# F0's convolution product split into odd and even nodes, and the node differences moved from GpSimd to VectorE

## The chip, the cores and the metric

The kernel runs on one core of a Trainium2 chip. The metric is the device time of one execution in microseconds (us), the median of three runs. The engines are named PE (TensorE), DVE (VectorE), ACT (ScalarE), POOL (GpSimd) and SP (SyncE, which issues nearly all DMAs).

## The reference

For 32 graphs of 256 nodes with 128 features, one layer computes three things from x and adds them up in a gated unit:

```python
h = relu(bn1(conv1d(xc, conv1_w)))            # 1 tap
h = bn2(conv1d(h, conv2_w, pad=8))            # 17 taps along the nodes
x_conv = relu(h + xc).T
s = x @ w_se.T + b_se                         # 3 numbers per node
A = exp(-squared_distances(s)) * mask
x_nmp = A @ relu(x @ w_msg.T + b_msg)
gi, gh = [x_conv, x_nmp] @ w_ih.T + b_ih, x @ w_hh.T + b_hh
r, z = sigmoid(gi_r + gh_r), sigmoid(gi_z + gh_z)
y = (1 - z) * tanh(gi_n + r * gh_n) + z * x
out = layernorm(x + y)
```

## The kernel before, in words

The 32 graphs are worked through in four groups of eight, each 2,048 columns wide (features on the partitions, nodes and graphs in the columns) and cut into four chunks of 512. A group has two stages. `gru_stage(g)` runs the gates chunk by chunk (k = 0 to 3) and, between them, `conv1`, the messages and the operands of the next group. `mix_stage(g)` runs the 17-tap convolution, the distances, the exponentials with their mask and the gathering products. Each engine has its own queue, written out by hand as a list of calls; semaphores tie the queues together. Stages run as mix 0, then gru g and mix g+1 for g = 0 to 2 in a loop, then gru 3.

The 17-tap convolution is not done tap by tap. The nodes are dealt into four phases, and nine products (`PRODUCTS`, n = 0 to 8, on operand slots H3, D2, D3, E1, F0, E3, F1, F2, F3) of sums and differences of phases with sums of taps give the four output phases. Every product is done three times, for the high and low parts of operand and weight (`three`: high by high, high by low, low by high). Slots E1, E3, F1, F2 and F3 (the keys of `THIRD`) are split once more into odd and even nodes. Their product is done by `halves`, with two 256-column results, and `third(g, i)` does one more 256-column product with pair sums of taps, which ACT copies out of PSUM and DVE adds to both halves. F0 (n = 4) is not split: `taps` does 5 taps of 512 columns, three times each, 15 products, from `V_hi` and `V_lo`.

Operands of the E and F slots are made a chunk at a time. `late_differences_e` and `late_differences_f` (DVE) make the E and F differences. `third_rows` (POOL, L1159) makes the differences of neighbouring nodes of F1, F2 and F3, two instructions per chunk. `late_hi`, `late_hi_f` (ACT) write the high parts, `late_lo`, `f0_lo`, `late_lo_f` (DVE) the low ones. Chunks 0 and 1 are made in the gru stage, 2 and 3 at the start of the mix stage.

The layer norm of the group before runs in the mix stage as well: per chunk k `norm_stats` (four statistics), `norm_mean` (four aggregates; releases POOL), `chunk_rstd` on POOL (an add at L1109 and a power at L1111 on 4 numbers per partition), `norm_shift` (DVE, waits for the power), and `normalise_rows` (ACT).

DVE's list of the mix stage, in the part that matters, is: differences of chunks 2 and 3, low parts of E and F0, `residual(3)`, masks 0 to 2 with `norm_stats` 0 and 1, `base(0)`, mask 3, `norm_mean` 0 and 1, `norm_stats(2)`, `base(2)`, `norm_stats(3)`, `base(1)`, `norm_mean` 2 and 3, `sums_lo(0)`, `base(3)`, `late_lo_f` twice, `norm_shift` 0 and 1, masks 4 and 5, `conv_sum(0)`, `norm_shift` 2 and 3, mask 6, `sums_lo(1)`, `add_third(0)`, `conv_lo(0)`, mask 7, `add_f1`, `conv_sum(1)`, `add_third(1)`, `conv_lo(1)`, `sums_lo(2)`, and the rest of phases 2 and 3.

PE needs from this list: low parts of the thirds before `third`; `sums_lo(p)` (semaphore `m_ready`) before the gathering product of the next pair of graphs (`gather(2)`, `gather(4)`, `gather(6)`), because both use the same PSUM bank; `add_third(0)` and `add_third(1)` (`copy_ready` 5 and 6) before the products F2 and F3; `c_ready` 4 (four times `conv_lo`) before the gates. At the end of the gru stage, product H3 of the mix stage waits for `residual(2)`, which frees its bank.

Of the kernel before, what the change touches and what calls it, by code (L numbers as in the profile page):

```python
# [17 lines left out]
ALU = mybir.AluOpType  # L18
# [31 lines left out]
NE, NV, NT, NTE = 3, 1, 5, 2  # L50
THIRD = {7: 0, 8: 1, 4: 2, 5: 3, 6: 4}
# [36 lines left out]
def build(nc, xt_d, xn_d, adj_d, first_d, wsm_d, wcv_d, idn_d, bmsg_d, out_d):  # L88
    with ExitStack() as ctx:  # L89
# [15 lines left out]
        V_hi, V_lo = sb("V_hi", [P, NV, SL], F32R), sb("V_lo", [P, NV, SL], F32R)  # L105
        T_hi, T_lo = sb("T_hi", [P, NT, 3 * HS], F32R), sb("T_lo", [P, NT, 3 * HS], F32R)
# [11 lines left out]
        c_hi, c_lo = sb("c_hi", [P, C], F32R), sb("c_lo", [P, C], F32R)  # L118
# [83 lines left out]
        f0hi_ready, f0_ready = sem("f0hi_ready"), sem("f0_ready")  # L202
        f_step, f1_kept, f1_added = sem("f_step"), sem("f1_kept"), sem("f1_added")
# [43 lines left out]
        def whole(t, s):  # L247
            return t[:, s, :] if s < NE else t[:, s - F0, :]
# [7 lines left out]
        def tap_pairs(f):  # L256
            return taps[:, 0:TAPS - 1, :].rearrange("p (s two k) o -> p s two k o", two=2, k=4)[:, :, :, f]

# [141 lines left out]
        def _(pe):  # L400
# [91 lines left out]
            def third(g, i):  # L492

                n = (3, 5, 6, 7, 8)[i]
                if i == NTE + 1:
                    pe.wait_ge(tw_ready, 2)
                bank = by_node(dist_bank[(0, 1, 1, 0, 0)[i]][:, CH // 2 * (i == 4):CH // 2 * (i == 4) + CH // 2])
# [22 lines left out]
            def taps(n, at, out):  # L520

                slot, f, extra = PRODUCTS[n]
                for t in at:
                    w = 4 * t if t == TG else (4 * t + f if f < 4 else TAPS + TG * (f - 4) + t)
                    if slot in THIRD:
                        vh, vl = (v[:, THIRD[slot], GB * t:GB * t + CH] for v in (T_hi, T_lo))
                    else:
                        vh, vl = (whole(v, slot)[:, GB * t:GB * t + CH]
                                  for v in ((ec_hi, ec_lo) if slot < NE else (V_hi, V_lo)))
# [4 lines left out]
            def conv2(g, n, first):  # L534
# [23 lines left out]
                if n >= 6 and not first:  # L558
# [40 lines left out]
            def mix_stage(g, first):  # L599
                for n in range(NP):  # L600
# [26 lines left out]
                    elif n == 5:  # L627
# [5 lines left out]
                        third(g, 2)  # L633

            def gates(g, k, last):
# [130 lines left out]
        def _(act):  # L766
# [70 lines left out]
            def slot_high(slot, src, done, n):  # L837

                act.wait_ge(done, n)
                dst = T_hi[:, THIRD[slot], 0:SL] if slot in THIRD else whole(V_hi, slot)  # L840
                nc.scalar.activation(dst, src, ACT.Copy).then_inc(slot_hi, 1)

            def late_hi(g, k):
# [3 lines left out]
                nc.scalar.activation(woven_two(V_hi[:, :, :], k), paired_two(late_slots(k, 4, 5)), ACT.Copy).then_inc(f0hi_ready, 1)  # L847

            def keep_thirds(g):

                act.wait_ge(third_done, 5 * g - 1)
# [3 lines left out]
            def keep_f1(g):  # L855

                act.wait_ge(third_done, 5 * g)
                act.wait_ge(t_step, 4 * g + 4)
                nc.scalar.activation(hn[:, 1, 0:CH // 2], dist_bank[1][:, 0:CH // 2], ACT.Copy,
                                     scale=v(SC2)).then_inc(f1_kept, 1)  # L860

            def late_hi_f(g, k):

                act.wait_ge(third_ready, 4 * g + k - 3)
                nc.scalar.activation(woven_two(T_hi[:, NTE:, 0:SL], k), paired_two(late_slots(k, 5, 8)), ACT.Copy)
# [14 lines left out]
            def pre(g, i):  # L880

                act.wait_ge(third_done, 5 * g - 4 + i)
# [11 lines left out]
            def relu2(g, c):  # L894
                act.wait_ge(t_ready, 4 * g + c + 1)
                nc.scalar.activation(phase(c_hi[:, :], c), grid(inner(c)), ACT.Relu).then_inc(chi_ready, 1)
# [9 lines left out]
            def mix_stage(g, first):  # L906
                if first:
# [29 lines left out]
                    relu2(g, 0)  # L937
# [10 lines left out]
                    pair_taps_hi()  # L948
# [4 lines left out]
                    sums_hi(g, 3)  # L953
                    return
# [25 lines left out]
                relu2(g, 0)  # L980
                keep_f1(g)
                normalise_rows(g - 1, 1)
                normalise_rows(g - 1, 2)
                relu2(g, 1)
                sums_hi(g, 2)
                normalise_rows(g - 1, 3)
                relu2(g, 2)
                sums_hi(g, 3)
                relu2(g, 3)

# [65 lines left out]
            def pair_taps_hi():  # L1056
                act.wait_ge(tsum_ready, 2)
                for f in (1, 2, 3):
# [713 lines left out]
```

## Time and profile before

| | |
|---|---|
| median of 3 runs | 288.44 us (288.43 to 289.11) |
| profiled execution, its own time | 288.87 us |
| its span, first to last instruction | 287.1 us |
| mean granted TensorE clock | 0.993 of full speed |
| DMA | 27.24 MB moved, 95 GB/s on average |

Times in the rows are counted from the start of the span. One turn of the loop takes 66.6 us; the rows below are from its middle turn (155.65 to 222.29 us) and the end of the gru stage ahead of it. A PE record lasts longer than the distance to the next one, since products are pipelined: the cost of a product is read from start to start. On DVE, too, the next instruction starts some 0.09 us ahead of the end of the one before.

### The profile page before, as it was taken

To read this page: it belongs to the slowest core of one execution; us is meant where nothing else is said; L and a number is where in the kernel's file an instruction comes from. 1 tells how busy PE (TensorE), PEld (TensorE's weight loads), DVE (VectorE), ACT (ScalarE), POOL (GpSimd) and SP (SyncE) were. 2 spreads that over 40 slices of the span, in tenths; PEclk is the share of its full clock that TensorE was granted. 3 is DMA by queue.
4 is the path that set the end of the run, shared out by engine and by line. 5 is a ranking of instruction groups with operands and counts; after the bars stand their busy time and mean duration, and the time that the engine had idled before them with its cause. 6 is when DMAs were issued, how large, how long until landed. Compare 5 with 4: busy or idle time off the path is not lost.

```text
span 287.1 us, 5026 instructions
## 1 busy us (share of the span) xinstructions
PE 279.2 (97%) x1502; PEld 235.1 (82%) x1502; DVE 248.9 (87%) x661; ACT 205.5 (72%) x472; POOL 59.1 (21%) x82
## 2 busy tenths in 40 slices
PE   8999999999999999999999999999999999999991
PEld 5787787888887889888888889988888798988881
DVE  2699999979999999759999999849999999836795
ACT  2897856698874949778885749868895776934363
POOL 2000006402202172002202245004200437000124
PEclk9999999999999999999999999999999999999997
DMA  7602451271114221562203040382211040260003
GB/s 240 245 2 74 147 178 43 89 253 38 61 38 113 73 73 41 151 251 73 73 37 110 2 144 37 126 275 74 73 37 37 0 146 1 110 183 0 36 3 110
DMA packets 12257, 27.24 MB, mean 95 GB/s; under 512 B 1362, under 2 KB 2132, under 8 KB 12116
## 3 DMA queue, kind: packets, MB, share of 16 engines
q1 hardware_dynamic: 11956, 26.03, 26.7%
q10 hardware_dynamic: 288, 1.05, 1.1%
q8 instruction: 6, 0.10, 0.1%
q14 instruction: 7, 0.06, 0.1%
HBM read 22.88 MB, written 4.19 MB: 94 GB/s over the span
## 4 chain that ended last, share of the span: by engine, by line
PE 92%; DVE 4%; issue 1%; ACT 1%; POOL 1%; POOLq 0%; DVEq 0%
PE bank L402 90%; PE bank L681 2%; DVE first L1454 1%; PE bank L456 1%; DVE xr L1671 0%; DVE xr L1676 0%; ACT hn L1025 0%; DVE first L1460 0%; POOL first L1111 0%; POOLq L89 0%; DVE xn L1467 0%; DVE hn L1482 0%; DVE hn L1662 0%; POOL first L1182 0%; ACT z L1020 0%
## 5 line engine op out<-in xcount | busy, mean ns | idle before, releaser
L402 PE MATMUL bank<-x_hi,w_hl 128*128 128x512 f32 (+1 forms) x122 | 44.6, 406 | 0.0
L402 PE MATMUL bank<-c_hi,w_hl 128*128 128x512 f32 (+1 forms) x98 | 35.2, 387 | 0.0
L1163 POOL TENSOR_TENSOR EF<-EF 128x198 f32<-128x198 f32 x12 | 7.9, 657 | 121.9 <-DVE EF L1340 121.9
L402 PE MATMUL bank<-T_hi,cw_hi 128*128 128x256 f32 (+1 forms) x87 | 28.6, 329 | 0.0
L402 PE MATMUL bank<-m_hi,w_hl 128*128 128x512 f32 (+1 forms) x74 | 27.0, 384 | 0.0
L402 PE MATMUL bank<-T_lo,cw_hi 128*128 128x256 f32 (+1 forms) x87 | 26.9, 309 | 0.0
L402 PEld LDWEIGHTS bank<-x_hi,w_hl 128*128 128x128 f32 x122 | 23.0, 188 | 4.6
L402 PE MATMUL bank<-T_hi,cw_lo 128*128 128x256 f32 (+1 forms) x87 | 26.7, 307 | 0.0
L402 PE MATMUL bank<-x_lo,w_hl 128*128 128x512 f32 (+1 forms) x61 | 23.9, 391 | 0.0
L402 PE MATMUL bank<-ec_hi,cw_hi 128*128 128x512 f32 x56 | 23.3, 416 | 0.0
L1653 DVE SCALAR_TENSOR_TENSOR hn<-xr,hn 128x512 f32<-128x512 f32 x15 | 12.5, 830 | 12.4 <-ACT hn L1011 12.4
L1010 ACT ACTIVATE xr<-bank,vec 128x512 f32<-128x512 f32 x16 | 11.0, 688 | 16.7 <-PE bank L402 16.7
L402 PE MATMUL bank<-ec_hi,cw_lo 128*128 128x512 f32 x56 | 22.1, 394 | 0.0
L402 PE MATMUL bank<-ec_lo,cw_hi 128*128 128x512 f32 x56 | 21.9, 391 | 0.0
L402 PEld LDWEIGHTS bank<-c_hi,w_hl 128*128 128x128 f32 x98 | 18.4, 188 | 3.9
L1109 POOL TENSOR_TENSOR first<-first,pconst 128x4 f32<-128x4 f32 x15 | 8.8, 587 | 56.1 <-DVE first L1460 56.1
L878 ACT ACTIVATE bank<-bank 128x512 f32<-128x512 f32 x18 | 10.3, 589 | 13.5 <-PE bank L402 9.1
L902 ACT ACTIVATE xn<-xn,first 128x128 f32<-128x128 f32 x48 | 19.4, 489 | 0.0
L402 PE MATMUL bank<-c_lo,w_hl 128*128 128x512 f32 (+1 forms) x49 | 18.9, 386 | 0.0
L1111 POOL TENSOR_TENSOR first<-first,pconst 128x4 f32<-128x4 f32 x15 | 18.4, 1227 | 1.2
L402 PE MATMUL bank<-first,xr 128*128 128x132 f32 x128 | 18.1, 281 | 0.0
L402 PEld LDWEIGHTS bank<-first,xr 128*128 128x128 f32 x128 | 16.9, 196 | 0.5 <-issue 0.2
(184 smaller groups left out, 836.7 us busy)
## 6 DMA issues: line engine op xcount, KB each, us to landing
adj<-adj_dram SPq DMA_DIRECT2D x16, 512.0 KB, 5.2
x<-xt_dram SPq DMA_DIRECT2D x16, 256.0 KB, 3.2
xn<-xn_dram SPq DMA_DIRECT2D x16, 256.0 KB, 4.8
out_dram<-xn SPq DMA_DIRECT2D x15, 256.0 KB, 2.1
xr<-xt_dram SPq DMA_DIRECT2D x12, 256.0 KB, 3.5
xn<-wcv_dram SPq DMA_DIRECT2D x1, 1024.0 KB, 7.5
xr<-xt_dram ACTq DMA_DIRECT2D x1, 768.0 KB, 6.0
EF<-wsm_dram SPq DMA_DIRECT2D x1, 512.0 KB, 3.4
```

The source lines that it names most:

```text
L402: return nc.tensor.matmul(out, lhs, rhs, start=start, stop=stop, skip_group_check=True)
L456: last = nc.tensor.transpose(lr_bank[:, i * N + mb * P:i * N + (mb + 1) * P], f32(U[:, i, mb]).rearrange("p b k -> p (b k)"), idn[:, :])
L681: turned = nc.tensor.transpose(turn_bank[k][:, j * P:(j + 1) * P], r[:, k % 2, j * P:(j + 1) * P], idn[:, :])
L878: nc.scalar.activation(side_bank[side][:, :], shared_bank[:, :], ACT.Copy).then_inc(copy_ready, 1)
L902: last = nc.scalar.activation(xn[:, n, :], xn[:, n, :], ACT.Identity, bias=shift[:, k, n - NB * k:n - NB * k + 1], scale=rstd[:, n:n + 1])
L1010: nc.scalar.activation(r[:, k % 2, :], r_bank[:, :], ACT.Tanh, bias=v(BR), scale=0.5).then_inc(r_ready, 1)
L1109: nc.gpsimd.tensor_tensor(dst, src, eps.broadcast_to(shape), ALU.add).then_inc(eps_added, 1)
L1111: return nc.gpsimd.tensor_tensor(dst, dst, pconst[:, 2:3].broadcast_to(shape), ALU.pow)
L1163: nc.gpsimd.tensor_tensor(next_diff(k), even[:, :, 2:], odd[:, :, 0:HQ - 2], ALU.subtract).then_inc(odd_step, 1)
L1454: last = nc.vector.bn_stats(stats[:, NB * k + j, :], node_rows(k)[:, j, :])
L1653: STT(hk, rk, 1.0, hk, ALU.add, ALU.mult).then_inc(gated_ready, 1)
```

## The change

F0 becomes a split slot like F1 to F3 (`NT` 6, `THIRD[3] = 5`): its product is done by `halves` (5 taps, 256 columns) at the same place of PE's list, and `third(g, 5)` (three taps, 256 columns) is added after `third(g, 2)`. The result of `third(g, 5)` is copied out by ACT (`keep_odd(g, 0)`) and added to output phase 0 by DVE (`add_f0`), so phase 0 is finished after phase 1. `V_hi`, `V_lo`, `f0_lo` and the F0 part of `late_hi` go; `late_hi_f` and `late_lo_f` take four slots (544 and 264 columns in place of 408 and 198). The two node differences of a chunk go from POOL to DVE (`next_differences`, `own_differences`). PE waits for `vc_ready` (all of `late_lo_f`) ahead of F0 rather than after E3, so `late_lo_f` of chunks 2 and 3 moves up in DVE's list. `norm_shift` and `norm_mean` change places. The c operands share the memory of T's tail. `pair_taps_hi` moves to the end of ACT's first mix stage.

```diff
-NE, NV, NT, NTE = 3, 1, 5, 2
-THIRD = {7: 0, 8: 1, 4: 2, 5: 3, 6: 4}
+NE, NT, NTE = 3, 6, 2
+THIRD = {7: 0, 8: 1, 4: 2, 5: 3, 6: 4, 3: 5}
...
                 elif n == 4:
-                    pe.wait_ge(f0_ready, 4 * g)
+                    pe.wait_ge(vc_ready, 4 * g)
...
-                if n >= 6 and not first:
+                if n in PHASES and not first:
                     halves(n, extra, side_bank[PHASES.index(n) % 2])
...
                         third(g, 2)
+                        pe.wait_ge(exp_ready, 8 * g + 7)
+                        third(g, 5)
...
+                if k == 0:
+                    pe.wait_ge(m_ready, 4 * g + 3)
                 part(in_bank, IMN, mk, start=True)
...
-            def third_rows(g, k):
-                pool.wait_ge(f_step, 4 * g + k + 1)
...
+            def next_differences(g, k):
+                dve.wait_ge(f_step, 4 * g + k - 3)
+                even, odd = node_halves(k)
+                TT(next_diff(k), even[:, :, 2:], odd[:, :, 0:HQ - 2], ALU.subtract).then_inc(odd_step, 1)
+
+            def own_differences(g, k):
+                dve.wait_ge(odd_step, 4 * g + k - 3)
+                even, odd = node_halves(k)
+                TT(even, even, odd, ALU.subtract).then_inc(third_ready, 1)
...
+            def add_f0(g):
+                dve.wait_ge(odd_kept, 2 * g)
+                dve.wait_ge(t_ready, 4 * g + 1)
+                add_odd(0, CH // 2).then_inc(f0_added, 1)
...
                 late_differences_f(g, 2)
+                next_differences(g, 2)
                 late_differences(3)
+                own_differences(g, 2)
                 late_lo(g, 2)
                 late_lo(g, 3)
-                f0_lo(g, 2)
-                f0_lo(g, 3)
+                next_differences(g, 3)
                 residual(prev, NC - 1)
+                own_differences(g, 3)
...
                 mask(g, 2)
-                norm_stats(prev, 1)
+                late_lo_f(g, 2)
+                late_lo_f(g, 3)
                 base(g, 0, first)
+                mask(g, 3)
+                norm_stats(prev, 1)
                 stats_done(1)
-                mask(g, 3)
+                sums_lo(g, 0)
                 norm_mean(0)
                 norm_mean(1)
+                base(g, 2, first)
+                base(g, 1, first)
                 norm_stats(prev, 2)
-                base(g, 2, first)
+                base(g, 3, first)
+                mask(g, 4)
+                norm_shift(prev, 0)
+                norm_shift(prev, 1)
                 norm_stats(prev, 3)
...
                 add_third(g, 0)
-                conv_lo(g, 0)
+                norm_mean(2)
+                norm_mean(3)
                 mask(g, 7)
                 add_f1(g)
                 conv_sum(g, 1, first)
                 add_third(g, 1)
-                conv_lo(g, 1)
+                conv_lo(g, 1, 1)
+                add_f0(g)
+                norm_shift(prev, 2)
+                norm_shift(prev, 3)
                 sums_lo(g, 2)
+                conv_lo(g, 0, 2)
```

## Rows read from the trace of the kernel before

**Rows 1.** The page's first part: busy time of each engine over the span.

```profile
PE 279.2 (97%) x1502; PEld 235.1 (82%) x1502; DVE 248.9 (87%) x661; ACT 205.5 (72%) x472; POOL 59.1 (21%) x82
```

**Rows 2.** All waits of PE: who released it, total us, times, longest.

```profile
PE bank L402 <- DVE m_hi L1205: 1.3, 1, 1.3
PE bank L402 <- DVE xr L1497: 0.8, 1, 0.8
```

**Rows 3.** Windows: one turn; the mix stage up to `sums_lo(2)`. Busy us per engine.

```profile
155.65:222.29 66.64, 66.64 (x375) 57.02 (x374) 59.85 (x167) 51.10 (x122) 15.08 (x16) 1.00 0.27 94
155.31:182.77 27.46, 27.46 (x180) 24.07 (x178) 26.51 (x83) 21.30 (x49) 10.49 (x12) 1.00 0.22 79
```

**Rows 4.** Timeline of PE: start us, duration, line, operation; middle turn.

```profile
151.48 0.50 PE L402 MATMUL bank<-ec_hi,cw_hi 128*128 128x512 f32 x1
...
167.97 0.59 PE L402 MATMUL bank<-V_hi,cw_hi 128*128 128x512 f32 x1
...
171.74 0.51 PE L402 MATMUL bank<-m_hi 32*128 32x256 f32 x8
172.18 1.13 PE L402 MATMUL bank<-z,msg 128*128 128x256 f32 x4
...
174.13 0.28 PE L402 MATMUL bank<-T_lo,cw_hi 128*128 128x256 f32 x1
...
175.32 0.28 PE L402 MATMUL bank<-T_hi,cw_lo 128*128 128x256 f32 x1
...
182.12 0.29 PE L402 MATMUL bank<-T_hi,cw_hi 128*128 128x256 f32 x1
...
183.60 1.10 PE L402 MATMUL bank<-z,msg 128*128 128x256 f32 x4
```

**Rows 5.** Lines by form, DVE: shapes, count, then total busy us, mean ns.

```profile
L1345 DVE TENSOR_TENSOR EF<-EF 128x132 f32<-128x132 f32 x12 | 7.7, 638 | 0.0
L1362 DVE TENSOR_TENSOR T_lo<-EF,T_hi 128x408 fp32r<-128x408 f32 x12 | 7.1, 591 | 0.0
L1300 DVE TENSOR_TENSOR ec_lo<-EF,ec_hi 128x272 fp32r<-128x272 f32 x16 | 7.0, 447 | 0.0
L1330 DVE TENSOR_TENSOR EF<-H 128x272 f32<-128x272 f32 x12 | 6.6, 550 | 0.0
L1352 DVE TENSOR_TENSOR T_lo<-EF,T_hi 128x272 fp32r<-128x272 f32 x12 | 6.6, 549 | 0.0
L1344 DVE TENSOR_TENSOR EF<-EF 128x136 f32<-128x136 f32 x12 | 3.6, 303 | 0.4
L1324 DVE TENSOR_TENSOR T_lo<-EF,T_hi 128x544 fp32r<-128x544 f32 x5 | 3.6, 720 | 0.0
```

**Rows 6.** Timeline of DVE, middle turn: residual, mask 0, statistics, means, mask 5, `conv_sum(0)`, `sums_lo(2)`.

```profile
150.74 0.69 DVE L1448 SCALAR_TENSOR_TENSOR xn<-xn,bank 128x512 f32<-128x512 f32 x1
...
162.62 0.69 DVE L1414 TENSOR_TENSOR z<-z,adj 128x512 f32<-128x512 f32 x1
...
169.07 0.86 DVE L1454 BATCH_NORM_STATS2 first<-xn 128x6 f32<-128x128 f32 x4
...
170.66 0.64 DVE L1460 BATCH_NORM_AGGREGATE first<-first 128x2 f32<-128x6 f32 x8
...
174.70 0.68 DVE L1414 TENSOR_TENSOR xr<-xr,adj 128x512 f32<-128x512 f32 x1
175.30 0.74 DVE L1433 SCALAR_TENSOR_TENSOR H<-bank,vec,H 128x512 f32<-128x512 f32 x1
...
182.77 0.68 DVE L1419 TENSOR_TENSOR m_lo<-bank,m_hi 128x512 fp32r<-128x512 f32 x1
```

**Rows 7.** Timeline of POOL, middle turn: power of chunk 2, add and power of chunk 3.

```profile
171.40 1.01 POOL L1111 TENSOR_TENSOR first<-first,pconst 128x4 f32<-128x4 f32 x1
172.38 1.71 POOL L1109 TENSOR_TENSOR first<-first,pconst 128x4 f32<-128x4 f32 x1
174.17 2.08 POOL L1111 TENSOR_TENSOR first<-first,pconst 128x4 f32<-128x4 f32 x1
```

**Rows 8.** Timeline of ACT, middle turn: `sums_hi(0)`.

```profile
168.36 0.60 ACT L825 ACTIVATE T_hi<-bank 128x512 fp32r<-128x512 f32 x1
```

More of the change, by code:

```diff
@@ L839, in slot_high @@
                 act.wait_ge(done, n)
-                dst = T_hi[:, THIRD[slot], 0:SL] if slot in THIRD else whole(V_hi, slot)
-                nc.scalar.activation(dst, src, ACT.Copy).then_inc(slot_hi, 1)
+                nc.scalar.activation(T_hi[:, THIRD[slot], 0:SL], src, ACT.Copy).then_inc(slot_hi, 1)
             def late_hi(g, k):
@@ L892, in half, with relu2 @@
                                      scale=v(SC2)).then_inc(p_ready, 1)
-            def relu2(g, c):
+            def relu2(g, c, first=False):
                 act.wait_ge(t_ready, 4 * g + c + 1)
+                if c == 0 and not first:
+                    act.wait_ge(f0_added, g)
                 nc.scalar.activation(phase(c_hi[:, :], c), grid(inner(c)), ACT.Relu).then_inc(chi_ready, 1)
@@ L947, in mix_stage @@
                     split_x(0, 1, True)
-                    pair_taps_hi()
                     relu2(g, 2)
@@ L953, in mix_stage @@
                     sums_hi(g, 3)
+                    pair_taps_hi()
                     return
@@ L1057, in pair_taps_hi @@
                 act.wait_ge(tsum_ready, 2)
-                for f in (1, 2, 3):
-                    last = nc.scalar.activation(tw_hi[:, 2 * f + 2:2 * f + 4, :], tap_pairs(f)[:, :, 0], ACT.Copy)
+                for f in range(4):
+                    last = nc.scalar.activation(pair_taps(tw_hi, f), tap_pairs(f)[:, :, 0], ACT.Copy)
                 last.then_inc(twhi_ready, 1)
@@ L1146, in _ @@
             pool.wait_ge(cw_ready, NP)
-            for f in (1, 2, 3):
+            for f in range(4):
                 step(tap_pairs(f)[:, :, 0], tap_pairs(f)[:, :, 0], tap_pairs(f)[:, :, 1], ALU.add)
@@ L1321, in slot_low @@
                 dve.wait_ge(slot_hi, n)
-                dst, hi = ((t[:, THIRD[slot], 0:SL] for t in (T_lo, T_hi)) if slot in THIRD
-                           else (whole(t, slot) for t in (V_lo, V_hi)))
+                dst, hi = (t[:, THIRD[slot], 0:SL] for t in (T_lo, T_hi))
                 TT(dst, src, f32(hi), ALU.subtract).then_inc(slot_lo, 1)
@@ L1345, in late_differences_f, with node_halves @@
                 TT(out[:, :, 1, 0:HQ // 2 - 1], even[:, :, 1:], odd[:, :, 0:HQ // 2 - 1], ALU.subtract).then_inc(ef_ready, 1)
+            def node_halves(k):
+                return (late_slots(k, 4, 8)[:, :, h * HQ:(h + 1) * HQ] for h in range(2))
+            def next_differences(g, k):
[6 more added lines that the diff above has]
+                TT(even, even, odd, ALU.subtract).then_inc(third_ready, 1)
             def late_lo(g, k):
@@ L1567, in mix_stage @@
                     setup_tap_lo(2, 9).then_inc(cw_ready, 1)
-                    conv_lo(g, 0)
+                    conv_lo(g, 0, 1)
                     sums_lo(g, 1)
@@ L1575, in mix_stage @@
                     split_x(0, 0, True)
-                    conv_lo(g, 1)
+                    conv_lo(g, 1, 2)
                     conv_sum(g, 2, first)
```

115 lines of the change are left out of this document (48 added, 67 removed).

## Prediction

> **What bounds the kernel now.** I read the page's shares of busy time first, then the waits of PE, then windows, then the timelines of PE, DVE, POOL and ACT in the loop's middle turn. PE is busy for 97% of the span [rows 1], and the whole list of its waits holds two, one at the start and one at the end [rows 2]. In a turn of the loop it is busy for all 66.64 us [rows 3]. So the time is that of PE's list: a product less is time won, as long as every semaphore that PE asks for is already there. That condition is nearly used up. Between 155.31 and 182.77 us DVE is busy for 26.51 of 27.46 us [rows 3], and its results arrive just in time: `residual(2)` starts at 150.74, ends at 151.43, and H3, which waits for it, starts at 151.48; `sums_lo(2)` ends at 183.45, and `gather(6)` starts at 183.60 [rows 4, 6]. DVE is a second bound, with a slack of some 0.1 us at two places.
>
> **PE's part.** F0 takes from 167.97 to 171.74, 3.77 us for 15 products of 512 columns. In a run of 256-column products the starts at 174.13 and 175.32 are ten products apart: 0.119 us each [rows 4]. The new F0 has 15 in `halves` and 9 in `third(g, 5)`, 24 x 0.119 = 2.86 us. Fifteen full products at twice 0.119 are 3.57, and the other 0.20 of the 3.77 is the entry behind a gathering product, which stays. Saved: 0.71 us a turn, between 0.6 and 0.91 (no entry cost). The new waits of PE are met: `vc_ready` is there at about 167.0 (below) for a product at 167.97; weights 6 are some 4 us old when `third(g, 5)` comes; the extra `m_ready` 3 ahead of the gates is already demanded by `gather(6)`.
>
> **DVE's part, start of the mix stage.** POOL's node differences cost DVE time today: L1345 takes 638 ns for 132 elements where its neighbour L1344 takes 303 for 136; L1330 and L1352 take 550 and 549 on average where L1300, of the same size, takes 447 [rows 5]. Per turn that is 4 x 0.335, and 12/3 x 0.10 twice; two of the four L1345 and all of the other two excesses fall into the mix stage: 0.67 + 0.41 + 0.41 = 1.49 us go with POOL's work. Two `f0_lo` go too, about L1344's size, 0.21 us from start to start: 0.42. Added are four differences of 264 to 272 elements; the trace has none on DVE, and by L1300 they are 0.36 each from start to start, 1.43 in all (bounds: 0.21 by L1344, 0.55 by L1345 if its 638 were its own). Net 0.5 us earlier: mask 0 moves from 162.62 [rows 6] to about 162.1.
>
> From there I add up the new order, with 0.60 us for a 512-column instruction (174.70 to 175.30) and 0.77 for four statistics [rows 6]. `late_lo_f` grows from 408 to 544 columns (591 to 720 ns [rows 5]) and from 198 to 264 (some 0.06 more by the same slope): 0.98 us for a chunk. Two masks, statistics, a mask, 1.96 for two chunks (done about 167.0), `base(0)`, mask 3, statistics: `sums_lo(0)` could start at 168.7, but `sums_hi(0)` on ACT, which doesn't move, ends at 168.96 [rows 8]. So 169.0, and the means of chunks 0 and 1 start at X = 169.6. `gather(2)`, at 172.18 - 1.8 since `third(g, 5)` comes only later, finds `m_ready` 1 in time.
>
> **The step that decides: `norm_shift(1)`.** After X come means (0.55), `base(2)`, `base(1)`, statistics, `base(3)`, mask 4; `norm_shift(1)` could run at X + 3.8. It waits for POOL's power of chunk 1, and before the change it stood several microseconds further from its means. POOL starts its first power 0.74 us after the means start (170.66 to 171.40 [rows 6, 7]). What happens when it asks while DVE runs instruction after instruction with both inputs in SBUF is in rows 7: the add asked at 172.38, when four `late_lo_f` instructions followed one another, took 1.71 us; the power asked at 174.17, within mask 4, took 2.08 us, and 1.01 before its end is 175.24, when mask 5 made way for `conv_sum(0)` at 175.30 [rows 6]. It got in neither between the four nor between the two masks. So now: the power of chunk 0 asks at X + 0.74, inside `base(2)`, gets in after `base(1)` at X + 1.7, ends at X + 2.75; the add of chunk 1 asks inside `base(3)` (from X + 2.5), gets in after mask 4 at X + 3.7; 0.2 of add and 1.01 of power end at X + 5.0. DVE stands for 1.2 us at `norm_shift(1)`. Behind it in the queue are `norm_stats(3)`, masks 5 and 6, `conv_sum(0)`, both `sums_lo`, both thirds' additions: everything PE waits for.
>
> The Trainium skill, page "SBUF — State Buffer", section "Who interferes with whom", says that a VectorE instruction with two SBUF inputs and a GpSimd instruction that reads SBUF exclude one another, and that the second to be issued is held until the first has finished. By that the power of chunk 0 would get in after `base(2)` alone, the wait of 1.2 us would be nothing, and the sum would be that of the first rival; rows 7 show a longer hold, and I go by them.
>
> **From there to PE.** `norm_shift(1)` at 174.6, statistics with their wait 0.97, mask 5, `conv_sum(0)`, mask 6: `sums_lo(1)` from 177.5 to 178.2, just in time for `gather(4)`. Then `add_third(0)`, means, mask 7, `add_f1`, `conv_sum(1)` (0.6 + 0.55 + 1.2 + 0.74, and 0.27 for two waits on its own results) and `add_third(1)`, done at 182.2. PE wants F3 at 182.12 - 0.71 = 181.4 and waits 0.8. `conv_lo(1)`, `add_f0` (0.60, in place of `conv_lo(0)`, which now comes later), two shifts 0.2: `sums_lo(2)` from 183.5 to 184.2, and `gather(6)` starts at 184.25 instead of 183.60: 0.65 us later, although PE's own list is 0.71 shorter. Behind that nothing more is late: the gates ask for `c_ready` 4 six microseconds after `gather(6)`, and DVE needs about 4.7 from `sums_lo(2)` on.
>
> At the end of the gru stage the longer `late_lo_f` of chunks 0 and 1 stands ahead of `residual(2)`: 2 x 0.19 = 0.38, of which some 0.2 is slack there or made up by the shorter `late_hi`. H3 starts 0.2 later (bounds 0 and 0.38). Of the gru stage the rest is even: four differences added, POOL's hindrance gone. In the first mix stage `pair_taps_hi` and the four low parts on POOL move beside the first gates; worth at most 0.3 us once, taken as nothing, since the loads of xn behind them have some 3 us to spare. ACT does 0.2 us less and 0.55 more a turn and is busy for 51.10 of 66.64 [rows 3], which hides it; without that cover it would be 0.35 a turn.
>
> **Sum.** 3 turns x (0.65 + 0.2) = +2.55 us. The profiled execution took 288.87, so 291.4 by its own time; it lies 0.43 above the median, so 291.0 against 288.44.
>
> **Rivals.**
>
> 1. POOL's power gets in after `base(2)`, as the page has it, or as POOL's wider differences did between two DVE instructions (the excess of L1330 and L1352 [rows 5] is DVE waiting for them). Then it ends at X + 2.1, the add at 2.4, and the second power starts just ahead of `base(3)`: no wait at `norm_shift(1)`. `add_third(1)` is done at 181.0, `sums_lo(2)` at 183.0, `gather(6)` at 183.08, 0.52 earlier; with the 0.2 at H3 that is -0.32 a turn: 287.5. It decides against me if the wait at `norm_shift(1)` is under 0.3 us. Against it: six waits of the small instructions in three turns, of which rows 7 show two, none ending early. Chance 0.22.
> 2. DVE keeps up everywhere, and the whole 0.71 a turn is won: 286.3. For it: POOL's hindrance gone, 1.49 in the mix stage. Against: it is eaten by the four differences, and slack is 0.1. Chance 0.08.
> 3. The differences cost 0.55 each, as L1345 does, because that is the price of their form and not of POOL: then 0.67 of relief is missing and 0.8 is added in each mix stage, 1.4 a turn: 295. Against it: L1344 has the same form at 303. Chance 0.07.
> 4. `norm_shift(1)` waits for 0.3 to 0.8 us, one hold of the two: 288.3 to 289.9. Chance 0.08.
>
> **Numbers.** My own forecast, a wait of 0.9 to 1.3 us and 289.9 to 292.3, has 0.55. The predicted time is 291.0. The range 287.2 to 292.3 takes in rivals 1 and 4 and leaves out 2 and 3 and a little more. A difference of 0.3% (0.87 us) is about what a measurement of this kernel can tell from no change. Faster than 287.57: rival 2 and just over half of rival 1, 0.21. Within 0.3%: the rest of rival 1 and half of 4, and a little of mine, 0.16. Slower: 0.63.
>
> **What would show it.** In the profile after: F0 and its third in about 2.9 us without gaps; L1345's successor at 0.30 and no POOL rows ahead of the means; in the waits, DVE's `norm_shift` waiting for POOL's power some 1.2 us in each of three turns; PE with new waits, for `add_third(1)` ahead of F3 and for `sums_lo(2)` ahead of `gather(6)`, and a smaller one at H3. I am wrong if `norm_shift(1)` finds its power done, or if PE has no waits in the loop.

## The result and the profile after

The changed kernel takes 290.02 us (median of 14 runs, 289.39 to 292.09), the kernel before 288.70 beside it (14 runs, 288.38 to 289.78): ratio 1.0041, 95% interval 1.0026 to 1.0057. It is slower by 0.4%, which is a little more than the 0.3% that can be told from no change. The profiled execution took 289.83 us with a span of 287.7, against 288.87 and 287.1 before: of about 1.0 us between them 0.6 lie in the span and the rest outside it. This pair is closer than the medians (1.32 us), mainly because this execution of the changed kernel came 0.43 us sooner to the first product H3 (13.76 against 14.19); what that hides is told at the end of this section.

The busy shares of the page, which answer to [rows 1]:

```profile
PE 277.8 (97%) x1529; PEld 235.3 (82%) x1529; DVE 250.3 (87%) x676; ACT 209.6 (73%) x464; POOL 34.8 (12%) x60
```

PE has 1.4 us less to do, and DVE 1.4 us more; POOL has lost two fifths. So PE had less to do, and the time went up all the same. The waits of PE, against the two of [rows 2] (who released it, total us, times, longest):

```profile
PE bank L406 <- DVE m_lo L1432: 1.6, 4, 0.5
PE bank L406 <- DVE m_hi L1202: 1.3, 1, 1.3
PE bank L406 <- DVE xr L1510: 0.7, 1, 0.7
PE bank L406 <- DMA xr<-xt_dram: 0.2, 1, 0.2
```

The last three lie outside the loop. The first is new: `m_lo` is what `sums_lo` writes, and it is waited for at `gather(6)`, once in the first group and once in each of three turns. Windows of one turn, and of its mix stage up to `gather(6)` (the second window of [rows 3] ends earlier, at `sums_lo(2)`), against [rows 3] (busy us of PE, PEld, DVE, ACT and POOL, granted clock, DMA share, GB/s):

```profile
150.31:217.07 66.76, 66.33 (x383) 57.22 (x382) 60.56 (x172) 52.42 (x118) 5.45 (x8) 1.00 0.27 94
155.53:183.88 28.35, 28.01 (x197) 25.29 (x195) 27.31 (x89) 20.81 (x44) 5.45 (x8) 1.00 0.20 73
```

A turn, from one `turn(2)` to the next, is 66.76 here and 66.80 in the turn before it; in the kernel before both are about 66.62. That is 0.16 us a turn more. PE's timeline of the middle turn, against [rows 4], shows where:

```profile
150.31 0.60 PE L688 MATMUL bank<-idn,xr 128*128 128x128 f32 x4
150.75 1.11 PE L406 MATMUL bank<-first,xr 128*128 128x132 f32 x8
151.95 0.50 PE L406 MATMUL bank<-ec_hi,cw_hi 128*128 128x512 f32 x1
...
168.45 0.47 PE L406 MATMUL bank<-TC_hi,cw_hi 128*128 128x256 f32 x1
...
170.93 1.13 PE L406 MATMUL bank<-z,msg 128*128 128x256 f32 x4
...
183.26 0.28 PE L406 MATMUL bank<-TC_hi,cw_lo 128*128 128x256 f32 x1
183.88 0.89 PE L406 MATMUL bank<-z,msg 128*128 128x256 f32 x3 [0.34 <-DVE m_lo L1432]
```

F0's halves start at 168.45, 16.50 behind H3 as before (16.49), and `gather(2)` comes 2.48 later, where it was 4.21; the nine products of F0's third follow further back. Read the whole from H3 (151.95) to `gather(6)` (183.88): 31.93 us, against 32.12 before. Ahead of `gather(6)` stands a gap of 0.62 from product to gather, where the same step took 0.18 before (183.42 to 183.60); so 0.44 is waiting, and the list itself is 0.63 shorter. H3 starts 1.20 behind the line before it, against 0.94 before: 0.26. From `gather(6)` to the next `turn(2)` it is 33.19 against 33.14. Together -0.63 + 0.44 + 0.26 + 0.05 = +0.12 in this turn.

DVE by form (count, then total busy us, mean ns of one), against [rows 5]:

```profile
L1366 DVE TENSOR_TENSOR TC_lo<-EF,TC_hi 128x544 fp32r<-128x544 f32 x12 | 9.2, 769 | 1.3 <-ACT TC_hi L871 1.3
...
L1361 DVE TENSOR_TENSOR TC_lo<-EF,TC_hi 128x272 fp32r<-128x272 f32 x12 | 5.3, 444 | 0.0
...
L1354 DVE TENSOR_TENSOR EF<-EF 128x272 f32<-128x272 f32 x12 | 5.2, 434 | 0.0
L1349 DVE TENSOR_TENSOR EF<-EF 128x264 f32<-128x264 f32 x12 | 5.1, 428 | 0.0
...
L1341 DVE TENSOR_TENSOR EF<-EF 128x132 f32<-128x132 f32 x12 | 3.5, 290 | 0.0
```

The two new differences (L1349, L1354) take what their size takes; the instruction of 132 elements fell from 638 to 290 ns, the 272 low parts from 549 to 444. DVE's timeline of the middle turn, against [rows 6]:

```profile
162.52 0.68 DVE L1427 TENSOR_TENSOR z<-z,adj 128x512 f32<-128x512 f32 x1
...
165.63 0.81 DVE L1366 TENSOR_TENSOR TC_lo<-EF,TC_hi 128x544 fp32r<-128x544 f32 x1 [0.46 <-ACT TC_hi L871]
...
169.74 0.69 DVE L1432 TENSOR_TENSOR TC_lo<-bank,TC_hi 128x512 fp32r<-128x512 f32 x1
...
170.89 1.26 DVE L1438 TENSOR_TENSOR H<-hn,x 128x512 f32<-128x512 f32 x2
...
173.45 0.68 DVE L1427 TENSOR_TENSOR z<-z,adj 128x512 f32<-128x512 f32 x1
174.05 0.23 DVE L1487 SCALAR_TENSOR_TENSOR first<-first 128x4 f32<-128x4 f32 x2
...
182.30 0.68 DVE L1382 TENSOR_TENSOR H<-H,hn 128x512 f32<-128x512 f32 x1
182.90 0.23 DVE L1487 SCALAR_TENSOR_TENSOR first<-first 128x4 f32<-128x4 f32 x2
183.05 0.68 DVE L1432 TENSOR_TENSOR m_lo<-bank,m_hi 128x512 fp32r<-128x512 f32 x1
```

At 174.05 both shifts, `norm_shift(0)` and `norm_shift(1)`, run straight behind mask 4: the wait on which the forecast rested does not exist. At the foot of it `sums_lo(2)` starts at 183.05, behind `add_f0` and the shifts of chunks 2 and 3, and ends at 183.73; `gather(6)` follows at 183.88. POOL's powers, against [rows 7]:

```profile
171.07 1.34 POOL L1119 TENSOR_TENSOR first<-first,pconst 128x4 f32<-128x4 f32 x1
...
172.67 1.01 POOL L1119 TENSOR_TENSOR first<-first,pconst 128x4 f32<-128x4 f32 x1
...
178.98 1.34 POOL L1119 TENSOR_TENSOR first<-first,pconst 128x4 f32<-128x4 f32 x1
```

The first power asks inside `base(2)` and is held for 1.34 - 1.01 = 0.33 us, that is up to 171.40, where `base(2)` has some 0.1 to go; the second runs unhindered.

The first group costs time as well, once. From the first H3 to the loop's first `turn(2)` it is 69.31 us in the kernel before (14.19 to 83.50) and 69.75 here (13.76 to 83.51); every other version with F0 split has 69.71 to 69.83, so this 0.4 to 0.5 us belongs to the change. PE waits 0.41 us for `sums_lo(2)` at `gather(6)` of the first mix stage, where it had no such wait. On DVE a low part of the convolution sum, two instructions ahead of `sums_lo(2)`, takes 1.23 us in place of 0.88. POOL makes the pair sums of taps there, four of them now that F0 is split, against three: before, they ended at 47.60, ahead of that instruction (48.08), and now at 48.34, within it (from 47.66). DVE and POOL before, then PE, DVE and POOL after:

```profile
48.08 0.88 DVE L1439 SCALAR_TENSOR_TENSOR c_lo<-H,c_hi 128x512 fp32r<-128x512 f32 x1
```

```profile
44.59 3.01 POOL L1120 TENSOR_TENSOR xn<-xn 128x256 f32<-128x256 f32 x3 [36.89 <-DVE cw_lo L1271]
```

```profile
50.29 1.10 PE L406 MATMUL bank<-z,msg 128*128 128x256 f32 x4 [0.41 <-DVE m_lo L1432]
```

```profile
47.66 1.23 DVE L1452 SCALAR_TENSOR_TENSOR TC_lo<-H,TC_hi 128x512 fp32r<-128x512 f32 x1
```

```profile
44.18 4.16 POOL L1128 TENSOR_TENSOR xn<-xn 128x256 f32<-128x256 f32 x4 [36.73 <-DVE cw_lo L1268]
```

### The profile page after: what moved, and what is told of

It is laid out like the page before. It is cut to its first block, busy times and chain, and to the rows that moved or that the text cites. A ratio compares the mean times of both kernels' runs of the same rounds, so it can differ in the third digit from the quotient of the medians.

```text
span 287.7 us, 5083 instructions
## 1 busy us (share of the span) xinstructions
PE 277.8 (97%) x1529; PEld 235.3 (82%) x1529; DVE 250.3 (87%) x676; ACT 209.6 (73%) x464; POOL 34.8 (12%) x60
## 4 chain that ended last, share of the span: by engine, by line
PE 52%; DVE 30%; issue 7%; ACT 6%; DMA 2%; POOL 1%; DVEq 1%; POOLq 0%; ACTq 0%
PE bank L406 50%; DVE H L1438 3%; DVE first L1467 3%; DVE xr L1427 2%; DMA xr<-xt_dram 2%; DVE H L1446 2%; DVE TC_lo L1366 2%; DVE first L1473 2%; DVE z L1427 1%; DVE TC_lo L1368 1%; DVE bank L1377 1%; DVE TC_lo L1452 1%; DVE H L1382 1%; DVE m_lo L1432 1%; ACT hn L1033 1%
## 5 line engine op out<-in xcount | busy, mean ns | idle before, releaser
L406 PE MATMUL bank<-TC_hi,w_hl 128*128 128x512 f32 (+1 forms) x122 | 42.9, 389 | 0.0
L406 PE MATMUL bank<-TC_hi,cw_hi 128*128 128x256 f32 (+1 forms) x110 | 36.3, 330 | 0.0
L406 PE MATMUL bank<-TC_hi,cw_lo 128*128 128x256 f32 (+1 forms) x110 | 33.8, 307 | 0.0
L406 PE MATMUL bank<-TC_lo,cw_hi 128*128 128x256 f32 (+1 forms) x110 | 33.8, 307 | 0.0
L1117 POOL TENSOR_TENSOR first<-first,pconst 128x4 f32<-128x4 f32 x15 | 3.6, 237 | 200.5 <-DVE first L1473 200.5
L406 PEld LDWEIGHTS bank<-TC_hi,w_hl 128*128 128x128 f32 x122 | 22.9, 188 | 5.2
L406 PE MATMUL bank<-TC_lo,w_hl 128*128 128x512 f32 (+1 forms) x61 | 23.7, 389 | 0.0
L406 PEld LDWEIGHTS bank<-TC_lo,cw_hi 128*128 128x128 f32 x110 | 20.7, 189 | 1.4
L406 PEld LDWEIGHTS bank<-TC_hi,cw_hi 128*128 128x128 f32 x110 | 20.7, 188 | 1.4
L406 PEld LDWEIGHTS bank<-TC_hi,cw_lo 128*128 128x128 f32 x110 | 20.7, 188 | 1.2
```

The lines of the kernel that those rows point to most:

```text
L406: return nc.tensor.matmul(out, lhs, rhs, start=start, stop=stop, skip_group_check=True)
```

## The experiments

All times of a turn are read from one `turn(2)` to the next, in the two turns that the profile holds whole.

**The changed kernel again**, for its own spread. No edit.

> The changed kernel unaltered, as the yardstick of this set. Theory A (each turn PE saves 0.62 us of products but loses 0.27 at H3, which waits for residual(2), and some 0.45 at gather(6), which waits for sums_lo(2)): a turn of 66.8 us, two waits in each of three turns, the first power of POOL at 1.34 us as in the first profile, ratio to the kernel before 1.003 to 1.006. Rival B (my forecast's step, POOL's power held behind two instructions of DVE, happens in some executions and not in others): this profile may show a power of 1.9 us or more and norm_shift(1) waiting some 1.2 us, a turn of 67.5.

290.02 us (289.45 to 290.82), ratio 1.0042 (1.0026 to 1.0057); turns 66.79 and 66.82, the same four waits of 1.6 us, the powers again 1.35. The reading above is not that of one execution.

**`sums_lo(2)` first**: ahead of `add_f0` and the shifts.

```
                 conv_lo(g, 1, 1)
+                sums_lo(g, 2)
                 add_f0(g)
                 norm_shift(prev, 2)
                 norm_shift(prev, 3)
-                sums_lo(g, 2)
```

> sums_lo(2) stands ahead of add_f0 and the two norm_shifts. Theory A: it is ready 0.75 us earlier, the wait at gather(6) (0.45 us in each of three turns) is gone, the gates' c_ready still in time; a turn 66.35 us, 1.3 us less in all than the changed kernel, about the time of the kernel before or just under it (ratio 0.999 to 1.001). Rival B: no change against the changed kernel, since the cost sits at norm_shift(1). Rival C (the sums are off the path and DVE's total is the bound): the wait moves to c_ready ahead of the gates, and a turn stays at 66.8.

289.86 us, ratio 1.0045 (1.0031 to 1.0060): nothing won; the turns are 66.96 and 66.97, even longer. The wait at `gather(6)` went, as it should, and another came up 8 us behind that place, at `conv1` of the next group's chunk 0, which needs x's low part. PE and then ACT of this kernel:

```profile
191.66 0.50 PE L406 MATMUL bank<-x_hi,w_hl 128*128 128x512 f32 x1 [0.35 <-DVE x_lo L1273]
```

```profile
188.17 0.63 ACT L903 ACTIVATE TC_hi<-H 128x512 fp32r<-128x512 f32 x1 [0.94 <-DVE H L1446]
188.71 1.65 ACT L909 ACTIVATE xn<-xn,first 128x128 f32<-128x128 f32 x4
190.27 0.62 ACT L785 ACTIVATE x_hi<-xr 128x512 fp32r<-128x512 f32 x1
```

ACT makes x's high part only behind the last normalisation, 1.65 us long, and that stands behind a high part that waits for `conv_sum` on DVE. The changed kernel has the same row earlier:

```profile
189.27 0.61 ACT L785 ACTIVATE x_hi<-xr 128x512 fp32r<-128x512 f32 x1
```

Counted from `turn(2)` it starts 38.96 us on there (150.31 to 189.27) and 39.61 here (150.66 to 190.27): with `sums_lo(2)` in front, the shifts and what ACT makes behind them come 0.65 us later, while PE comes sooner. So the shifts sit too late for two engines at once: their place holds `sums_lo(2)` up, and moving only `sums_lo(2)` makes ACT late.

**A PSUM bank of its own for the turn of chunk 2**, so that H3 need not wait for `residual(2)`. The products of phases 1 and 3 of the convolution sum then accumulate onto the transposed rows, so these two phases are not the reference's; no work is left out.

```
+        def turned_in(k, last):
+            return bank[0] if k == 2 and not last else turn_bank[k]
...
-                    pe.wait_ge(y_ready, 4 * g - 1)
+                    pe.wait_ge(y_ready, 4 * g - 2)
```

> The transposed rows of chunk 2 go to PSUM bank 0, so that H3 doesn't wait for residual(2). Theory A: H3 starts 0.27 us earlier; but sums_lo(2) is DVE's and stays where it is, so the wait at gather(6) grows by the same 0.27 and the turn stays at 66.8 or falls by less than 0.1. Rival D (the two losses add up, DVE being paced by PE): 0.27 a turn, 0.8 us in all.

289.95 us, ratio 1.0041 (1.0028 to 1.0054), turns 66.72 and 66.70. From `turn(2)` to H3 the time fell from 1.64 to 1.30 us, and from H3 to `gather(6)` it grew from 31.93 to 32.21. The step from product to gather is as it was (0.64 against 0.62). What is won at H3 is given back 4.3 us behind it, at the transposes of U, the attention rows that DVE writes. PE of the changed kernel, then of this one:

```profile
155.96 0.61 PE L460 MATMUL bank<-idn,U 128*128 128x128 f32 x4
```

```profile
156.20 0.65 PE L463 MATMUL bank<-idn,U 128*128 128x128 f32 x4
```

They start 0.43 us behind the transposes before them there (155.53), and 0.75 us behind here (155.45). H3 comes sooner, and U does not; DVE sets the time of both U and `sums_lo(2)`.

**Both edits together**, with the same remark.

> Both edits. Theory A: sums_lo(2) is no longer late, so the 0.27 at H3 shows too as far as DVE has the slack (0.3 us are left): a turn of 66.1 to 66.2, 1.9 us less than the changed kernel, faster than the kernel before by 0.2 to 0.4%. Rival D: the same 66.1. Rival B: 66.8 still.

289.95 us, ratio 1.0047 (1.0030 to 1.0065), turns 66.96 and 66.89: H3 and `gather(6)` come without a wait (31.70 us between them, against 31.45 in the version with `sums_lo(2)` first: the wait for U again), and the 0.7 us of waiting for x's low part are back.

**The normalisation earlier**: means of chunks 2 and 3 behind mask 5, their shifts behind the first `add_third` and `add_f1`, and on ACT the two normalisations three entries earlier each (not shown in the cut).

```
                 mask(g, 5)
+                norm_mean(2)
+                norm_mean(3)
                 conv_sum(g, 0, first)
...
                 add_third(g, 0)
-                norm_mean(2)
-                norm_mean(3)
+                norm_shift(prev, 2)
                 mask(g, 7)
                 add_f1(g)
+                norm_shift(prev, 3)
...
                 add_f0(g)
-                norm_shift(prev, 2)
-                norm_shift(prev, 3)
                 sums_lo(g, 2)
```

> Means of chunks 2 and 3 directly behind mask 5, their norm_shift behind the first third's addition and add_f1, normalise_rows 2 and 3 each one place earlier on ACT; add_f0 still ahead of sums_lo(2). Theory A2 (two late results, each hidden behind the other: sums_lo(2) behind add_f0, and x's high part behind normalise_rows(3)): the wait for x_lo that the last set showed can't appear, but sums_lo(2) is still late: the wait at gather(6) stays at 0.3 to 0.45 us, a turn of 66.6 to 66.8, at most 0.5 us less in all. Rival E (the shifts' move alone is the loss): the wait at gather(6) goes, and the kernel is as fast as before or faster.

289.74 us, ratio 1.0042 (1.0023 to 1.0061), turns 66.71 and 66.73. PE's waits for `m_lo` fall from 1.6 to 1.0 us over the span, and none for x appears: both places are better, neither is clear, since `add_f0` still stands ahead of `sums_lo(2)`.

**The same, and `sums_lo(2)` ahead of `add_f0`**, with ACT's last normalisation ahead of the high part that waited.

```
-                add_f0(g)
                 sums_lo(g, 2)
-                conv_lo(g, 0, 2)
+                add_f0(g)
                 conv_sum(g, 2, first)
+                conv_lo(g, 0, 2)
...
+                normalise_rows(g - 1, 3)
                 relu2(g, 0)
-                normalise_rows(g - 1, 3)
                 relu2(g, 2)
```

> The same means and shifts, normalise_rows(3) ahead of relu2(0), and sums_lo(2) ahead of add_f0, conv_sum(2) ahead of conv_lo(0). Theory A2: both waits go, what stays is H3's 0.27 against 0.62 of products: a turn of 66.3 us, 1.4 us less than the changed kernel in the span, ratio to the kernel before about 0.9985 to 1.000 (0.2 us outside the span stay). Rival C (DVE's total is the bound): 66.7 as in all variants so far.

288.40 us (287.96 to 290.06, 12 runs), ratio to the kernel before 0.9995 (0.9981 to 1.0009); turns 66.29 and 66.23. Of PE's waits three outside the loop are as they were; the fourth:

```profile
...
PE bank L406 <- DVE m_lo L1432: 0.4, 1, 0.4
...
```

This one wait for `m_lo` that is left is the first group's. The place itself:

```profile
183.30 0.28 PE L406 MATMUL bank<-TC_hi,cw_lo 128*128 128x256 f32 x1
183.41 0.81 PE L406 MATMUL bank<-z,msg 128*128 128x256 f32 x3
```

0.11 from product to gather, with the products unchanged in kind and number: over three turns 1.6 us less than the change as it stood (1.3 by the two ratios), by order alone. This shows that the order of DVE's and ACT's tail, not DVE's total, cost the time at `gather(6)`. It is the best version found, and no faster than the kernel before: its turns are 0.36 us shorter, 1.1 us over three, but the 0.4 to 0.5 us of the first group and some 0.2 us outside the span stay, and the ratio's interval takes in the rest.

**The same with a bank of its own for the turn of chunk 2**, and with its four transposes as plain products with the identity, the first of which starts the bank afresh.

```
+                        turned = mm(out, block, idn[:, :], start=(j == 0), stop=(j == NB - 1))
```

> The same, and chunk 2's transposed rows in PSUM bank 0. Theory A2: H3's wait goes too, as far as turn_rows behind it doesn't wait for DVE instead (0.2 us were seen there in the set before): a turn of 66.1 to 66.3. Rival C: 66.7.

288.78 us, ratio 0.9997 (0.9977 to 1.0016), turns 66.41 and 66.38 where 66.1 to 66.3 were expected. It does not tell H3's wait apart, because the edit has a price that I had left out:

```profile
150.26 1.05 PE L409 MATMUL bank<-idn,xr 128*128 128x128 f32 x8
151.15 1.11 PE L409 MATMUL bank<-first,xr 128*128 128x132 f32 x8
```

The four transposes were 4 records with 0.44 us up to the next line (150.31 to 150.75 above); as plain products they are 8 records with 0.89.

**H3's wait by another way**: in the best version the low parts of F0 to F3 of chunk 1 are taken from before the turn of chunk 2 and put behind the attention rows.

```
+                late_lo_f(g, 1)
                 late_differences_f(g, 2)
...
                             late_lo_f(g + 1, 0)
-                            late_lo_f(g + 1, 1)
```

> The reordered version with the low parts of F1 to F3 of chunk 1 (1.0 us on VectorE) taken from the stretch before the turn of chunk 2 and put behind the attention rows, ahead of the differences of chunk 2. Theory A (H3 waits 0.26 us a turn for residual(2), because VectorE comes late to it by the slower low parts): residual(2) runs right behind the transposes of chunk 2, the gap between turn(2) and H3 falls from 1.19 to 0.85 to 0.95 us, the turn from 66.26 to 66.0, 287.3 to 288.0 us, ratio to the kernel before 0.996 to 0.998. Rival G (what is won at H3 is lost behind it, as it was with a bank of its own for chunk 2: VectorE's work as a whole then comes too late to the sums of the thirds or the rows): the gap falls, the turn stays at 66.2 to 66.4, ratio 0.999 to 1.001.

288.97 us, ratio 1.0006 (0.9996 to 1.0016), turns 66.42 and 66.42. The rival G holds. PE and then DVE:

```profile
151.10 1.11 PE L406 MATMUL bank<-first,xr 128*128 128x132 f32 x8
...
152.05 0.50 PE L406 MATMUL bank<-ec_hi,cw_hi 128*128 128x512 f32 x1
...
182.05 0.28 PE L406 MATMUL bank<-TC_hi,cw_lo 128*128 128x256 f32 x1
182.47 0.39 PE L406 MATMUL bank<-TC_hi,cw_hi 128*128 128x256 f32 x1
```

```profile
181.71 0.70 DVE L1377 TENSOR_TENSOR bank<-bank,hn 128x512 f32<-128x512 f32 x1
```

H3 comes 0.95 behind the line before it, as in the kernel before: the wait that the change had added is gone. But `add_third(1)` (L1377) starts at 181.71 and ends at 182.41, and F3, which writes the bank that it reads, starts at 182.47, 0.42 behind the product before it where the usual step is 0.12. From H3 to F3 it is 30.42 us against 29.98 in the version before it (151.92 to 181.90): 0.44, of which 0.30 stand at F3 itself, and more than the 0.24 won at H3.

**The same move with the bank as well.**

> The same move in the version in which the turn of chunk 2 also has a PSUM bank of its own. Theory A: H3's wait was gone there already and came back as a wait for the attention rows, which stand behind the low parts on VectorE; with the 1.0 us of low parts out of the way the rows come in time, and the turn falls from 66.40 to 66.0 to 66.1, 287.3 to 288.0 us. Rival G: 66.3 to 66.5 as without the move, 288.5 to 289 us.

290.26 us, ratio 1.0074 (1.0051 to 1.0097), about 66.9 a turn: slower than each edit alone. The plain products keep `residual(2)` waiting for PE for 0.75 us, and F3 waits as above.

**The node differences on POOL again, F0 split** as in the change.

```
+            def third_rows(g, k):
...
+                nc.gpsimd.tensor_tensor(next_diff(k), even[:, :, 2:], odd[:, :, 0:HQ - 2],
+                                        ALU.subtract).then_inc(odd_step, 1)
...
-                next_differences(g, 2)
                 late_differences(3)
-                own_differences(g, 2)
```

> The changed kernel with the node differences of the four slots on POOL again, two instructions of 264 and 272 elements a chunk. Theory A2 by rows of before and after: DVE loses 1.4 us of differences in the mix stage and gets back a hold by POOL four times, each now some 0.1 longer than the 0.33 to 0.43 of before, 1.9 us or so: the differences on DVE were the cheaper way, so DVE is 0.3 to 0.5 us later a turn and the waits at H3 or gather(6) grow by that: 67.1 to 67.3 a turn, 1 to 1.5 us more in all. Rival F (moving the differences to DVE is the loss): a turn of 66.3 or less, faster than the kernel before.

290.93 us, ratio 1.0074 (1.0059 to 1.0088), turns 67.19 and 67.26: 0.4 us a turn slower than the change. The wait for `m_lo` stays (1.5 us over the span), and another is listed in the loop:

```profile
...
PE bank L406 <- DVE xn L1472: 0.8, 3, 0.3
...
```

It is H3 waiting for `residual(2)`: from `turn(2)` H3 comes 0.18 us later than in the changed kernel, and ahead of the first third PE loses 0.19 more. So the move of the differences to DVE is the half of the change that pays, once F0 is split.

**The differences on DVE alone**, F0 whole: the kernel before with `next_differences` and `own_differences` of three slots on DVE in the places of the change, and POOL's pair gone.

```
-                    third_rows(g, k)
...
                 late_differences_f(g, 2)
+                next_differences(g, 2)
                 late_differences(3)
+                own_differences(g, 2)
```

> The kernel before, with the node differences of the three late slots 5 to 7 on VectorE and F0 still whole: the half of the change that takes work from GpSimd, without the half that takes products from TensorE. Theory A (TensorE is full; VectorE's time counts only where it ends a wait of TensorE): VectorE loses GpSimd's hold of the port and has the chain of differences nearer, so it comes earlier to the sums of the thirds, but TensorE has next to no wait in the kernel before that this could remove (1.3 and 0.8 us over the whole span): a turn of 66.5 to 66.7 us against 66.64, 288.2 to 288.9 us, ratio 0.998 to 1.001. Rival F (the differences on VectorE cost time by themselves): a turn over 66.9 us, over 289.5 us. The time outside the span (1.8 us in the kernel before, about 2.05 in the changed one) tells whether those 0.2 us come with this half of the change.

288.78 us (288.49 to 289.52, 11 runs), ratio 1.0008 (0.9999 to 1.0017), turns 66.57 and 66.57: PE was already full and has no wait to lose. By itself this half is worth nothing in the kernel before. The four kernels make a square: to the kernel before the ratios are 1.0008 with the differences moved, 1.0074 with F0 split and the new order, 1.0041 with both. The loss comes with F0's half. Its POOL rows, with the order of DVE as before:

```profile
171.83 1.72 POOL L1109 TENSOR_TENSOR first<-first,pconst 128x4 f32<-128x4 f32 x1
173.63 2.08 POOL L1111 TENSOR_TENSOR first<-first,pconst 128x4 f32<-128x4 f32 x1
```

The long holds of [rows 7] are here within 0.01 us without any difference on POOL: they belong to what DVE runs at that place, not to POOL's load. This kernel also bears on the time outside the span (execution less span): 1.79 us in the kernel before (mean of 23 runs), 1.95 here, 1.99 to 2.06 in the versions with F0 split and the differences on DVE (2.3 in the last one below), and 1.78 in the one that has them on POOL.

**When the power asks**: spare instructions of 4 elements on DVE, one ahead of `base(2)` and two ahead of mask 7, shift the moment of asking within the instruction that runs.

```
                 norm_mean(1)
+                step_aside(0)
                 base(g, 2, first)
...
                 norm_mean(3)
+                step_aside(1)
+                step_aside(2)
                 mask(g, 7)
```

> The changed kernel with spare instructions of 4 elements on VectorE (results unused, some 0.09 us each): one between the means of chunk 1 and base(2), two between the means of chunk 3 and mask(7). They move the moment at which GpSimd's first power asks, measured from the start of the VectorE instruction that is then running: from 0.18 us after the start of base(2) to about 0.09, and from 0.18 after the start of mask(7) to about 0. In the kernel before, and in the kernel with the differences alone, an instruction of GpSimd that asked 0.01 before or 0.07 us after such a start was held for 1.5 and 1.07 us, over the instruction that was running and those right behind it; in the changed kernel the power that asked 0.18 after the start was held for 0.33, to 0.51 after that start. Theory P (the moment of asking within the instruction decides whether it gets in at that instruction's end): the power in base(2) is held over base(1) too, for 0.9 to 1.1 us (a record of 1.9 to 2.1), the power at mask(7) over add_f1 too; norm_shift(1) on VectorE then waits 0.3 to 1.2 us, as the prediction had it, and the turn is 67.2 to 68 us against 66.8. Theory Q (the wait for a running instruction ends at its end, whatever the moment; the long holds of the kernel before have another reason in the instructions there): the powers are held 0.42 and 0.5 us (records of 1.43 and 1.5), norm_shift(1) waits for nothing, the turn is 66.9 to 67.1 by the 0.27 us of spare work.

290.93 us, ratio 1.0074 (1.0049 to 1.0099), turns 67.01 and 67.03: theory Q's numbers. The power at mask 7, and DVE there:

```profile
...
179.26 1.49 POOL L1120 TENSOR_TENSOR first<-first,pconst 128x4 f32<-128x4 f32 x1
```

```profile
179.20 0.69 DVE L1428 TENSOR_TENSOR xr<-xr,adj 128x512 f32<-128x512 f32 x1
179.80 0.68 DVE L1383 TENSOR_TENSOR H<-H,hn 128x512 f32<-128x512 f32 x1
```

Asked 0.06 us after mask 7's start, the power is held for 0.48, to 179.74, just before that mask's successor starts at 179.80. In the kernel before the power that asked 0.07 after the start of mask 4 was held over the next mask too. So the moment of asking alone did not make that long hold; the add of [rows 7], which asked 0.01 us ahead of an instruction's start, has no counterpart here. What made the two long holds stays open.

## Why the prediction was right or wrong

The direction was right, the time within the range (290.02 against 291.0), and the step that was to decide it was wrong. That the number came so near is luck: the wait that the forecast rested on was absent, and terms that it did not have stood in its place.

| step (of the middle turn where nothing else is said) | forecast | measured |
|---|---|---|
| F0 and its third on PE | -0.71 (0.6 to 0.91) | -0.63 |
| one difference on DVE, start to start | 0.36 | 0.34 to 0.35 |
| mask 0 | 0.5 earlier | 0.10 earlier on the clock of the trace; 0.57 earlier from H3 |
| wait at `norm_shift(1)` | 1.2 | 0 |
| wait of F3 for `add_third(1)` | 0.8 | 0 |
| `gather(6)`, from H3 | 0.65 later | 0.19 earlier |
| H3, by the longer low parts | 0.2 later | 0.26 later |
| first group, once | 0 (at most 0.3) | 0.4 to 0.5 |
| turn, mean of two | 0.85 | 0.16 |
| time outside the span | 0 | about +0.2 |
| whole | +2.55 | +1.32 by the medians, +0.96 by the profiled pair |

**Held up.** PE's list, the price of the differences, the end of POOL's hindrance (638 to 290 ns), and H3's delay came as worked out. So did the place: `gather(6)` waiting for `sums_lo(2)`, because `add_f0` and two shifts stand ahead of it. Moving `add_f0`, the shifts and ACT's normalisations took that wait away and brought the turn from 66.8 to 66.26.

**The step that failed** is "DVE stands for 1.2 us at `norm_shift(1)`". I took the 1.71 and 2.08 us of [rows 7] as the rule for any small POOL instruction that asks while DVE runs back to back. The Trainium skill, page "SBUF — State Buffer", section "Who interferes with whom", lets the second instruction wait only until the first has finished. The changed kernel agrees with it as to the power: every power at `base(2)` and at mask 7 was held for 0.33 to 0.37 us, and with the spare instructions for 0.41 to 0.49, each time up to about the end of the one instruction then running. It does not agree as to what DVE ran beside the power: `add_f1`, also with both inputs in SBUF, took its usual 0.68 us at 179.80, while the power ran from 179.74 to 180.75. Nor do the two long holds of the kernel before agree with it, and no run here explains them. With that wait goes F3's, which was worked out from it.

**A second step that failed** is the first mix stage, "worth at most 0.3 us once, taken as nothing". It cost 0.4 to 0.5 us, and not at xn's loads but through DVE: POOL's fourth pair sum runs into the low part that `sums_lo(2)` stands behind. That the one makes the other longer is read from the traces (0.88 us in the two profiles with three sums, 1.23 in the twelve with four) and not tested by a run of its own.

**Why it was still slower.** By the first rival, which had the powers right, the time should have been 287.5, -0.32 a turn. It missed by more than my forecast did. Measured from H3, `gather(6)` came 0.19 earlier and not 0.52. Of these 0.33 us, 0.27 arose at `sums_lo(0)`, which starts at 169.74, 17.79 behind H3, where the sum had 169.0, 17.52 behind it: the low parts of F0 to F3 waited 0.46 for ACT's high part at 165.63, a wait that is not in my sum. 0.06 more a turn went at H3 and 0.05 behind `gather(6)`. That makes +0.12 in this turn (0.16 by the mean of two) where the rival had -0.32, and some 1.4 us over three. Two terms more, which none of the forecasts had, are the 0.4 to 0.5 us of the first group and the 0.2 us outside the span; the latter comes with the differences on DVE, and why is open. Together they make about 2.1 of the 2.3 us between the rival's -0.96 and the measured +1.32.

So "slower" came out with 0.16 us a turn in place of 0.85, and by another sum: 0.44 us of waiting at `gather(6)` and 0.26 at H3 against 0.63 saved, and the first group's 0.4 to 0.5 us once. And the wait at `gather(6)` is not a cost of the change as such: with the tail reordered it is gone. H3's wait could be removed too, but the time came back as a wait for U or for `add_third(1)`. DVE is busy for 27.31 of 28.35 us up to `gather(6)`, which would explain why nothing could be moved there without a loss; this is argued, not shown.

## What to carry to other kernels

When the engine that sets the time is full and another follows it with 0.1 us of slack, a shorter list on the first is worth only what the second can follow; look for the places where they meet, here H3, F3, `gather(6)` and the next group's `conv1`, and time all of them in the new order, since the move that ends one wait can make the next. Time the first, unlooped stage too: here it cost about as much as the three turns together. The order that paid had to serve two engines at once: the shifts and normalisations moved earlier and `sums_lo(2)` ahead of `add_f0`, and either move alone won nothing that can be told from the change itself. And a long duration of a waiting instruction in one place is no price for the same instruction elsewhere: where a rule of the Trainium skill and such a row differ, both ends belong in the sum with near equal chances, until the reason for the row is known.

## What the runs showed of the hardware

A small POOL instruction that asks while DVE runs an instruction with two inputs in SBUF was held for the rest of that instruction (0.33 to 0.49 us in all versions with the new order), but for 1.5 us over four such instructions and for 1.07 us over two masks in the old order, with or without POOL's own larger work. DVE's `add_f1`, with two inputs in SBUF, ran at its usual 0.68 us beside such a power. With larger work on POOL it is otherwise: its differences made a DVE instruction of 132 elements take 638 ns instead of 290 (290 also where only the differences had moved). The four 128 x 128 transposes of a chunk took 0.44 us to the next line and 0.89 as plain products with the identity. And some 0.2 us outside the span came and went with the engine that makes two small differences a chunk.
